# Moving statistics and pick marking off VectorE in a Mamba and mixture-of-experts kernel, with finer weight loads, halved expert products and a rearranged tail

## The edit

- VectorE's `x2_moments` (bn_stats and bn_aggr) becomes one of ScalarE: a copy with a summed second result, then a square around the mean with a summed second result.
- The one-hot marking of the picks is made unit by unit: GpSimd subtracts, ScalarE takes the absolute value and then relu(1 - |d|). The last part's marking stays on VectorE.
- The gate and up weights are loaded in four quarters instead of two halves.
- In groups with one product buffer, silu, the product and the next gate and up product go by halves.
- Picks are added from group 49 on instead of 54; seven units instead of six are added in the groups.
- The last unit is added tile by tile, with a semaphore of its own for its last four gathers, and its end is finished tile by tile.
- Register loads of expert numbers spread over four bodies; `out_moments` stands one chunk later.

```diff
-ADDED_IN_GROUPS = 6
+ADDED_IN_GROUPS = 7
-NUMBERS_AT = (12, 13, 15)
+NUMBERS_AT = (12, 13, 15, 15)
...
-                return 54 + 63 * v // 11
+                return 49 + 63 * v // 11
-                return 1 + 77 * (v - ADDED_IN_GROUPS) // 10
+                return 4 + 77 * (v - ADDED_IN_GROUPS) // 10
...
+                sp.wait_ge(s_sum, UNITS * NCH - 6)
+                gate_up_quarter(2)
                 sp.wait_ge(s_cm, UNITS * NPAIR - 2)
                 weights_in(WD[:, 0:NE // 2, :], downT[:, 0:NE // 2, :], s_dw)
-                sp.wait_ge(s_sum, UNITS * NCH - NCH // 4)
-                weights_in(WGU[:, NE // 2:NE, :], gate_upT[:, NE // 2:NE, :], s_ew)
+                sp.wait_ge(s_scan, UNITS * NCH - 2)
+                gate_up_quarter(0)
+                sp.wait_ge(s_sum, UNITS * NCH - 4)
+                gate_up_quarter(3)
                 sp.wait_ge(s_scan, UNITS * NCH)
-                weights_in(WGU[:, 0:NE // 2, :], gate_upT[:, 0:NE // 2, :], s_ew)
+                gate_up_quarter(1)
...
                     for j in range(GT):
+                        if j == GT // 2 and 0 < step < ONE_PRODUCT:
+                            pe.wait_ge(s_h, 2 * step)
                         t = pe.matmul(product_of(step)[:, j * 2 * P:(j + 1) * 2 * P], xgT[g % 2][:, j * P:(j + 1) * P],
...
+                def mark(b):                                   # ScalarE
+                    act.activation(away, away, ACT.Abs).then_inc(s_abs, 1)
...
+                    act.activation(onehot[:, :, (b - first) * TPU:(b - first + 1) * TPU, :], away, ACT.Relu,
+                                   scale=-1.0, bias=1.0).then_inc(s_oh, 1)
+
+                def x2_moments(b):                             # ScalarE
+                    act.wait_ge(s_res, b + 1)
...
+                    for j in range(TPU):
+                        t = act.activation(xn2[:, j, :], X2[:, b * TPU + j, :], ACT.Copy, accum_out=nsum[:, j:j + 1])
+                    t.then_inc(s_nsum, 1)
+                    act.wait_ge(s_nsum, b + 1)
+                    act.activation(nng[:], nsum[:], ACT.Copy, scale=-1.0 / DM).then_inc(s_nng, 1)
+                    act.wait_ge(s_nng, b + 1)
+                    for j in range(TPU):
+                        t = act.activation(xn2[:, j, :], X2[:, b * TPU + j, :], ACT.Square, bias=nng[:, j:j + 1],
+                                           accum_out=nsq[:, j:j + 1])
+                    t.then_inc(s_nsq, 1)
...
                     silu_x(u + 1, 0)
+                    mark(u - 3)
                     silu_x(u + 1, 1)
...
-                    rstd(nmv, nln, nrs, nng, s_nmv, s_nln, s_nrs, s_nng, u - 2)
                     x_norm(u + 2)
                     decays(u, 10)
                     high_parts(u + 1)
+                    x2_moments(u - 2)
                     decays(u, 11)
...
+                    for half in range(2):                      # ScalarE, groups with one product
+                        act.wait_ge(s_gu, 2 * step + 1 + half)
+                        act.activation(sg[step % 2][:, half * UT // 2:(half + 1) * UT // 2].rearrange("p (j c) -> p j c", c=P),
+                                       half_of(step, half).rearrange("p (j a c) -> p j a c", j=GT // 2, a=2)[:, :, 0, :],
+                                       ACT.Silu).then_inc(s_sg, 1)
...
+                def mark(b):                                   # GpSimd
+                    pool.tensor_tensor(away, ief[:].unsqueeze(1).unsqueeze(1).to_broadcast([P, TOPK, TPU, NE]),
+                                       I8F[:, b * TPU:(b + 1) * TPU, :].rearrange("p j k -> p k j")
+                                       .unsqueeze(3).to_broadcast([P, TOPK, TPU, NE]), ALU.subtract).then_inc(s_away, 1)
...
-                    x2_moments(u - 2)                          # VectorE's body
...
-                    for k in range(4, ROUTE_CHUNK - 1):
+                    for k in range(4, ROUTE_CHUNK):
                         chunk(u, k)
-                    mark_picks(u)
-                    chunk(u, ROUTE_CHUNK - 1)
                     route(u)
...
-                    for k in range(10, 13):
+                    for k in range(10, 14):
                         chunk(u, k)
                     out_moments(u - 1)
...
+                def add_last():                                # VectorE
...
+                    for j in range(TPU):
+                        if j == 0:
+                            dve.wait_ge(s_g[v % 2], 16 * NL * (v // 2 + 1) - 16 * TOPK)
+                        if j == TPU - 1:
+                            dve.wait_ge(s_gl, 16 * TOPK)
+                        for k in range(TOPK):
...
+                        t = dve.bn_stats(fst[:, j, :], SH[:, v * TPU + j, :])
```

More of the change, by code:

```diff
@@ L233, in mamba_moe_kernel @@
             mo = msb("mo", [P, TPU, DM])
-            nst = msb("nst", [P, TPU, 6])
-            nmv = msb("nmv", [P, TPU, 2])
+            nsum = msb("nsum", [P, TPU])
+            nsq = msb("nsq", [P, TPU])
             nln = msb("nln", [P, TPU])
@@ L254, in mamba_moe_kernel @@
             incl = msb("incl", [P, NE, MAXT])
+            away = incl[:].rearrange("p e j -> p (e j)")[:, 0:TOPK * TPU * NE].rearrange("p (k j e) -> p k j e", k=TOPK, j=TPU)
             place = msb("place", [P, MAXT, NE])
@@ L322, in mamba_moe_kernel @@
             s_mng, s_mnm, s_nng, s_nnm = msem("s_mng"), msem("s_mnm"), msem("s_nng"), msem("s_nnm")
-            s_res, s_nst, s_nmv, s_nln, s_nrs = (msem(n) for n in ("s_res", "s_nst", "s_nmv", "s_nln", "s_nrs"))
+            s_res, s_nsum, s_nsq, s_nln, s_nrs = (msem(n) for n in ("s_res", "s_nsum", "s_nsq", "s_nln", "s_nrs"))
             s_xn2, s_T2, s_xn2T = msem("s_xn2"), msem("s_T2"), msem("s_xn2T")
@@ L326, in mamba_moe_kernel @@
             s_stx, s_stT, s_lgst = msem("s_stx"), msem("s_stT"), msem("s_lgst")
+            s_away, s_abs = msem("s_away"), msem("s_abs")
             s_iota, s_rc, s_fo, s_oh = msem("s_iota"), msem("s_rc"), msem("s_fo"), msem("s_oh")
@@ L338, in mamba_moe_kernel @@
             s_g = [msem(f"s_g{i}") for i in range(2)]
-            s_acc = msem("s_acc")
+            s_gl, s_acc = msem("s_gl"), msem("s_acc")
             s_fst, s_fmv, s_fln, s_frs, s_fnm, s_fn, s_fin, s_out = (msem(n) for n in ("s_fst", "s_fmv", "s_fln", "s_frs", "s_fnm", "s_fn", "s_fin", "s_out"))
@@ L344, in product_of, with half_of @@
                 return RB[0] if step < ONE_PRODUCT or (step - ONE_PRODUCT) % 2 else PAB
+            def half_of(step, half):
+                return product_of(step)[:, half * UT:(half + 1) * UT]
             def counts_at(q):
@@ L582, in _, with gate_up_quarter @@
                     load(g)
+                def gate_up_quarter(i):
+                    es = slice(i * NE // 4, (i + 1) * NE // 4)
+                    weights_in(WGU[:, es, :], gate_upT[:, es, :], s_ew)
+                sp.wait_ge(s_sum, UNITS * NCH - 6)
+                gate_up_quarter(2)
                 sp.wait_ge(s_cm, UNITS * NPAIR - 2)
                 weights_in(WD[:, 0:NE // 2, :], downT[:, 0:NE // 2, :], s_dw)
-                sp.wait_ge(s_sum, UNITS * NCH - NCH // 4)
-                weights_in(WGU[:, NE // 2:NE, :], gate_upT[:, NE // 2:NE, :], s_ew)
+                sp.wait_ge(s_scan, UNITS * NCH - 2)
+                gate_up_quarter(0)
+                sp.wait_ge(s_sum, UNITS * NCH - 4)
+                gate_up_quarter(3)
                 sp.wait_ge(s_scan, UNITS * NCH)
-                weights_in(WGU[:, 0:NE // 2, :], gate_upT[:, 0:NE // 2, :], s_ew)
+                gate_up_quarter(1)
                 sp.wait_ge(s_cm, UNITS * NPAIR - 1)
@@ L832, in count_picks @@
                     q = ROUTE_AT.index(u)
-                    pe.wait_ge(s_oh, q + 1)
+                    pe.wait_ge(s_oh, sum(PARTS[q]))
                     if q == 0:
-                        pe.wait_ge(s_rc, 1)
+                        pe.wait_ge(s_rc, 2)
                     pe.wait_ge(s_scan, u * NCH + ROUTE_CHUNK - 1)
@@ L851, in early_numbers @@
                 def early_numbers(u, i):
-                    if u in NUMBERS_AT:
-                        at = NUMBERS_AT.index(u) * NUMBERS_A_BODY + i
-                        if at < len(LOADED_IN_SCAN):
+                    for n, body in enumerate(NUMBERS_AT):
+                        at = n * NUMBERS_A_BODY + i
+                        if body == u and at < len(LOADED_IN_SCAN):
                             one_number(*LOADED_IN_SCAN[at])
@@ L931, in product_free @@
                     elif step < ONE_PRODUCT:
-                        pe.wait_ge(s_h, step)
+                        pe.wait_ge(s_h, 2 * step - 1)
                     elif step == ONE_PRODUCT:
@@ L935, in product_free @@
                     else:
-                        pe.wait_ge(s_h, step - 1)
+                        pe.wait_ge(s_h, 2 * step - 2)
                 def shared_hidden(n, mm):
@@ L949, in shared_down @@
                     o = output_of_shared(n)
-                    pe.wait_ge(s_h, step_of_chunk(n, HST - 1) + 1)
```

(128 more changed lines are left out.)

## The program it belongs to

```
x = x + layernorm(mamba(layernorm(x)))        # 256 inner channels, 16 states
x = x + layernorm(moe(layernorm(x)))          # 32 experts, 4 picked per token, and a shared one
state_t = exp(delta_t * A) * state_{t-1} + B_t * x_t ;  y_t = state_t . C_t + D * x_t
out = sum_k score_k * expert_{idx_k}(x) + shared(x)
```

## Where the time went without the edit

| | us |
|---|---|
| time, median of 3 (lowest, highest) | 1610.85 (1609.75, 1611.8) |
| the profiled execution, its span | 1606.73, 1604.9 |
| busy: TensorE / VectorE / ScalarE / GpSimd | 1419.6 / 1314.8 / 872.0 / 1165.8 |

### Its profile

One profiled execution on the slowest core, in us unless ns is written; L12 is line 12 of the kernel. 1 busy time (PEld: TensorE's weight loads), 2 busy tenths in 40 slices (PEclk: granted clock), 3 DMA queues, 4 the chain that ended last, 5 costly groups with the idle time before them and its releaser, 6 DMA issues.

```text
span 1604.9 us, 19739 instructions
## 1 busy us (share of the span) xinstructions
PE 1419.6 (88%) x5560; PEld 808.0 (50%) x5560; DVE 1314.8 (82%) x1930; ACT 872.0 (54%) x1583; POOL 1165.8 (73%) x763
## 2 busy tenths in 40 slices
PE   5989988988988889899898888779999999999992
PEld 2334434434434334443343333248789999966662
DVE  7999999999999999999999989974553355556674
ACT  5647658658567275665764817336354444424344
POOL 1566667667666479999898867987677747777775
PEclk9899999999999799999999979999999999999997
DMA  6322332423324324342322212287667767633332
GB/s 201 106 92 101 130 102 105 138 85 121 133 77 142 107 86 133 107 162 81 104 97 103 91 62 86 94 290 216 193 198 209 201 172 204 184 95 90 100 102 74
DMA packets 172504, 207.80 MB, mean 129 GB/s; under 512 B 17650, under 2 KB 137202, under 8 KB 163698
## 3 DMA queue, kind: packets, MB, share of 16 engines
q1 hardware_dynamic: 154002, 169.28, 33.1%
q0 software_dynamic: 16384, 33.59, 7.1%
q10 hardware_dynamic: 2016, 3.67, 0.7%
HBM read 129.40 MB, written 77.07 MB: 129 GB/s over the span
## 4 chain that ended last, share of the span: by engine, by line
PE 37%; issue 17%; DVE 16%; ACT 15%; POOL 13%; DMA 1%; SPq 1%; POOLq 0%; DVEq 0%; ACTq 0%
ACT ARENA L1185 6%; DVE RB L1527 6%; PE Y L779 6%; PE RB L977 5%; POOL ARENA L1390 5%; PE RB L1001 5%; POOL rows L1465 4%; PE PAB L977 4%; DVE ARENA L1533 4%; POOL xs_scratch L378 3%; PE PAB L710 2%; PE Y L990 2%; PE Y L968 2%; PE RB L955 2%; PE RB L760 1%
## 5 line engine op out<-in xcount | busy, mean ns | idle before, releaser
L1390 POOL TENSOR_TENSOR ARENA<-ARENA 128x2048 f32<-128x2048 f32 x127 | 575.7, 4533 | 172.9 <-DVE ARENA L1533 171.5
L1533 DVE TENSOR_TENSOR_SCAN ARENA<-ARENA,RB 128x1024 f32<-128x1024 f32 x256 | 585.5, 2287 | 9.7 <-DVE RB L1527 0.9
L779 PE MATMUL Y<-ARENA,idf 128*128 128x512 f32 x1024 | 500.5, 613 | 12.0 <-POOL ARENA L1390 11.5
L1185 ACT ACTIVATE ARENA<-dl,Aneg 128x510 f32<-128x510 f32 x512 | 337.3, 710 | 189.4 <-DVE ARENA L1533 188.4
L1465 POOL DMA_INDIRECT rows<-ys_scratch,IDX x256 | 246.5, 963 | 103.5 <-issue 81.5
L1527 DVE TENSOR_TENSOR RB<-xc,RB 128x1024 f32<-128x1024 f32 x256 | 309.6, 1209 | 0.8 <-PE RB L760 0.8
L779 PEld LDWEIGHTS Y<-ARENA,idf 128*128 128x128 f32 x1024 | 196.1, 195 | 191.8 <-issue 148.4
L760 PE MATMUL RB<-bcs,selb 96*128 96x512 bf16 x512 | 157.6, 390 | 107.2 <-DVE ARENA L1533 103.4
L378 POOL DMA_INDIRECT xs_scratch<-stage,IDX x144 | 145.8, 1012 | 61.3 <-issue 35.4
L760 PEld LDWEIGHTS RB<-bcs,selb 96*128 96x128 bf16 x512 | 40.1, 99 | 281.5 <-DVE ARENA L1533 191.7
L378 POOL DMA_INDIRECT xs_scratch<-hsb,IDX x112 | 110.7, 988 | 38.5 <-issue 33.5
(11 more groups left out here) (173 smaller groups left out, 1932.0 us busy)
## 6 DMA issues: line engine op xcount, KB each, us to landing
ARENA<-c_scratch SPq DMA_DIRECT2D x64, 1024.0 KB, 4.8
xs_scratch<-zrow SPq DMA_DIRECT2D x88, 256.0 KB, 6.6
xg<-xs_scratch SPq DMA_DIRECT2D x88, 256.0 KB
ys_scratch<-yo SPq DMA_DIRECT2D x88, 256.0 KB
xn_scratch<-xn SPq DMA_DIRECT2D x16, 256.0 KB, 2.4
xn2T_scratch<-xn2T SPq DMA_DIRECT2D x16, 256.0 KB, 2.1
ARENA<-in_gate_upT SPq DMA_DIRECT2D x2, 2048.0 KB, 10.7
rows<-ys_scratch,IDX POOLq DMA_INDIRECT x256
```

Of the source, the lines that this page charges most:

```text
L779: t = pe.matmul(Y[h][:], idf[:], state[k % H_RING][:, i * UT:(i + 1) * UT], start=False, stop=p == NPAIR - 1 and i == NP2 - 1)
L1185: t = act.activation(a[:, i, :, 1:SEQ], dl[:, u % 2, h, :, 1:SEQ], ACT.Exp, scale=Aneg[:, h, n:n + 1])
L1390: pool.tensor_tensor(state_pair[p % (H_RING // NH)], state_pair[p % (H_RING // NH)], Cq[n % CQ_RING][:, at_c:at_c + CW].unsqueeze(1).to_br ...
L1533: dve.tensor_tensor_scan(state[k % H_RING], decay[k % A_RING], RB[k % 2][:], 0.0, ALU.mult, ALU.add).then_inc(s_scan, 1)
```

## Measured

Run time stayed within half a per cent, up by 0.24%.

The changed kernel takes 1612.24 us, the median of 12 runs (1610.53 to 1615.3), against 1609.34 us of the kernel before in 12 runs; the ratio is 1.0024, with a 95% interval of 1.0014 to 1.0034. So it is slower by about 0.2%. The profiled execution has a span of 1610.3 us, against 1604.9 us.

The account below looks back on a forecast made before the run. VectorE was taken to set the scan's pace, then TensorE to be full and GpSimd's gathers to set the end; 22 + 5 + 5 + 16 + 3 = 51 us, shaded for collisions, gave 1564 us, range 1547 to 1588.

Parts of the forecast that it names:

- The scan gets 22 us shorter, since VectorE loses 30 us of work: Scan until about 1062 us: VectorE sheds residual statistics, two markings and waits, some 30 us, of which 22 us was counted.
- the marking's 1.2 us: Scan, 630 to 830 us: marking gives nearly full GpSimd one more subtraction of about 1.2 us in each of 12 units.
- ScalarE has 70 us of slack in 200: Scan: ScalarE has 70 us of slack in 200 for its added passes, but sits ahead of the decays.
- The way in which the prediction said it could end slower, at 1620 us: Scan: ScalarE's 4.5 us more per unit delays decays and every scan by 4 us a unit; chance of slower 0.03.
- the eight passes: Scan, ScalarE: the residual statistics take eight passes of about 0.42 us per unit.
- Some 11 us had been counted for the two routing bodies: Scan, VectorE: two markings of picks go, 3.33 and about 5.8 us, with 1.95 us of waiting for the counts.
- the wait for the counts: Scan, marking of picks: VectorE's 1.95 us wait for the counts was to go with the markings.
- The weights in quarters give 5 us: Behind the last scan: gate and up quarters leave a smaller last transfer, 5 us off the 12.17 us chain step.
- The halves give 5 us: Groups before the 17th: products split in halves let TensorE, idle 7 of 40 us, resume earlier, 5 us.
- The gathers lose 16 us of their stall: End, GpSimd's 256 gathers: the first unit's sum comes five groups earlier, taking 16 us off a 21.7 us stall.
- 3 us less was expected: Behind the last gather: of four sums, 4.6 us, only one is left to wait, 3 us less.
- the 19 counted: Kernel's end: 16 us off the gathers' stall and 3 us off the sums behind the last gather.

## Review

### Why the prediction was wrong

The prediction was 1564 us, in a range of 1547 to 1588 us: five gains with a sum of 51 us, a few us of them held back. The kernel came out at 1612.24 us, 0.24% slower than before.

**The main cause.** The statistics of the residual rows were moved from VectorE, where they took 1.25 us a unit, to ScalarE, where they take 3.74 us in one block ahead of results that other engines wait for (`nrs`, the inverse deviation, above all). Putting the statistics alone back on VectorE took the kernel from a ratio of 1.0024 to one of 0.9897, 20.4 us. Of these, some 13 us were a wait of GpSimd for the inverse deviation: with GpSimd's small product, which needs it, one place later and nothing else altered, the kernel took a ratio of 0.9943. The rest lay behind the scan, above all in the early expert groups, where the last unit's statistics hold ScalarE's silu back: TensorE idled 4.17 us for it and was at half clock for 6.8 us. With the last two units' statistics on VectorE as well, the stretch of these groups fell from 77.7 to 72.6 us and the kernel to a ratio of 0.9892.

**"The scan gets 22 us shorter, since VectorE loses 30 us of work": this step failed.** The scan ended 10.4 us later. VectorE was busy nearly all the time, but only just the last of several loops. In bodies 4 to 7, 1.25 us of its work turned into 1.70 us of waiting, against 0.6 us of waiting before, and the body stayed at 61.3 us. In bodies 9 to 13, those with scatters, GpSimd hardly paused but for its issues; it got 1.14 us of marking and 1.1 to 2.6 us of waiting for `nrs`, and the five bodies together grew by 17.7 us. Of these, putting the statistics back on VectorE took away 12.6 us, and the marking put back as well another 4.7 us. The prediction had seen GpSimd full there and had charged it with the marking's 1.2 us, and left the wait out.

**"ScalarE has 70 us of slack in 200": true as a sum, and it was the wrong question.** ScalarE was busy at most 143 us of 200. But its order is fixed, and the block stood ahead of `nrs`, two softpluses and a copy. The way in which the prediction said it could end slower, at 1620 us, named ScalarE's load, by way of the decays. The decays are not what was late: no wait of VectorE's scans for them shows in the trace, and the engines held up were GpSimd, by `nrs`, and TensorE, by softplus. So the right engine was named with the wrong path. Its size for that way, 4 us a unit, was come near only in bodies 9 to 13 (3.5 us a body).

**Cost of the eight passes.** The prediction took 0.42 us each, 3.4 us, and the block is 3.74 us with three small operations and eight reads of the accumulator, which fetch the summed results. The size was about right, so this is not what failed. The Trainium skill, "ScalarE: Activation LUTs", section "What ACT_TABLE_LOAD costs", has 186 ns + 0.833 ns an element for an activation, and 93 ns more for a bias by pointer: 293 and 386 ns for 128 elements, an estimate by that page. The trace agrees: 292 and 386 ns. The read of 185 ns behind each comes on top.

**The marking.** Some 11 us had been counted for the two routing bodies. Putting the marking back cost them 6.5 us together, or 5.3 us with the statistics on VectorE too; the wait for the counts, which was to vanish with it, stayed (2.48 us against 1.95 us in body 8, 4.00 us against 1.95 us in body 14). In the changed kernel the move is worth 0.45%. With the statistics back on VectorE its worth could not be told from none, since bodies 9 to 13 took back 4.7 of the 5.3 us.

**"The weights in quarters give 5 us": wrong.** From the end of the scan to the first gate and up product it was 13.6 us before. With the statistics on VectorE, where the chain runs through this load, it is 16.4 us, of which the last quarter's transfer is 16.1 us, where the last half's in the kernel before was 12.17 us. All four quarters were issued between 1053.8 and 1057.0 us in that run, the scan ending at 1056.3 us, so they were hardly spread. The quarters were not tried alone.

**"The halves give 5 us": too large.** With the statistics on VectorE the stretch of the early groups takes 72.6 us against 74.3 us before, 1.7 us less; in the changed kernel the last unit's statistics turn this into 2.7 us more.

**"The gathers lose 16 us of their stall": right, and only partly paid out.** The first to the last gather took 16.5 us less. But the additions behind the last gather then waited for ScalarE to normalise four other units, so from the last gather's start to the end of the kernel it took 7.3 us more, where 3 us less was expected. The prediction had kept the gathers as what sets the end, with TensorE just behind. It is TensorE's last products and the finishing of the other units that set it now, and from the last silu to the end 10.9 us were gained of the 19 counted.

### What to carry to other kernels

Work can be moved off the busiest engine without any gain: before the move, ask what the receiving engine does next and who waits for that. An engine's busy share says how much fits in, and its order says where; here 3.7 us in front of a small result cost 13 us, and the same work cost none of it when the consumer asked for the result one step later. And where another engine is nearly as full, as GpSimd was in the bodies with scatters (182.6 of 200 us, beside VectorE's 191.8), what is freed on the busiest one is worth nothing until the other's loop is shortened as well.

### What the runs showed of the hardware that was not expected

- Each second result of an activation is fetched by an instruction of 185 ns, 128 of them in this kernel, for tiles whose activation takes 292 or 386 ns. Four bn_stats and four bn_aggr on VectorE take 1.25 us for a unit; eight such activations with their reads and three small operations on ScalarE take 3.74 us, up to the inverse deviation.
- TensorE fell to half clock once in each body of 4 to 7, behind idle times of 2.15 and 0.88 us with four short transposes between them. With the statistics on VectorE it idled 2.39 us before a product at 452.2 us, and the four products behind that took the 1.88 us of full clock, though two of the four bodies still had a shorter stretch at half clock. What tells these cases apart was not tried.
- In the bodies with scatters, taking 1.1 us of work off GpSimd shortened nothing while the statistics were on ScalarE: its wait for ScalarE grew from 2.44 to 3.52 us. With the statistics on VectorE the same step shortened the five bodies by 4.7 us.
- In the kernel before, VectorE's marking of 128x3072 elements took 3.33 us in the first routing body, where GpSimd did nothing at the time, and 5.83 us in the second, where it began while a product of GpSimd ran and ended 3.2 us behind that product's end. With the marking alone put back in the changed kernel it took 7.98 us there, and again ended 3.2 us behind the product. GpSimd's next scatter took 3.94 us instead of 1.01 us in both. So the two engines held each other up; the cause was not tried.
